# State-space stage: which states' products run on TensorE, GpSimd and VectorE

## The chip, the core and the metric

One core of a Trainium2 chip runs the whole program once. The metric is the device time of one execution in microseconds; the kernel before takes 3049.25 us, the median of three runs (3046.94 to 3053.98). The core has five instruction streams that meet only at semaphores: PE (TensorE), DVE (VectorE), ACT (ScalarE), POOL (GpSimd) and SP, which issues the DMAs. Each runs its own instructions in the order in which the program lists them.

## The reference, cut to what matters

The program is a network of twelve sublayers on an activation of 32 x 64 rows of 256 columns. The change is in the eleventh, a selective state space with 512 channels and 16 states:

```python
xz = jnp.einsum('bld,ed->ble', x, W_in)
xp, z = jnp.split(xz, 2, axis=-1)
xc = silu(causal 4-tap convolution of xp)
Bm, Cm = 16 columns each of xc @ W_x.T
delta = softplus(dt @ W_dt.T + b_dt)
dA = jnp.exp(delta[..., None] * -jnp.exp(A_log))
dBx = delta[..., None] * Bm[:, :, None, :] * xc[..., None]
h = dA_t * h + dBx_t                       # over the 64 steps of a row
y = jnp.einsum('bles,bls->ble', hs, Cm) + xc * Dp
y = y * silu(z)
return jnp.einsum('ble,de->bld', y, W_out)
```

## The kernel before, in words

`state_space(k)` first makes xc, z, delta and the rows of Bm and Cm (the block named `ssp_`), and then runs the loop over the states (the block named `ssm_`). Channels lie on partitions, four tiles of 128 (E4 = 4), and time on the free axis. The loop takes eight **passes** (NC2 = 8) of 256 time columns, and in each pass sixteen **states** s, so that one operand of one state is 128 x 1024 numbers. n = 16 * pass + s counts the 128 states in a row. In a pass every state goes through five steps:

- **decay**: ACT writes exp(delta * A) by four ACTIVATE (L3465).
- **B product** u * Bm, where u = delta * xc: one product of 128 x 1024 on POOL (L3502, into `drive`), or, for the states in `B_ON_TENSOR`, `driven(n)` on PE (L3396): eight matmuls, 16 rows of the profile, of the turned u (`uT`) with a diagonal matrix that ACT fills from the column of Bm (`diagonal`, L3442). Such a state's decay goes to `drive` in SBUF and its B product to the PSUM slot; for the others it is the other way round.
- **scan** h = dA * h + dBx: one TENSOR_TENSOR_SCAN on DVE (L3532 or L3534).
- **C product** h * Cm: on POOL for the states in `on_gpsimd` (`weigh`, L3492), on DVE for the rest (L3539).
- **total**: `total(n)` on PE adds the product to `p_y` in PSUM (L3412, two matmuls, four rows).

Below, a state is called a **G state** where its C product is POOL's and a **V state** where it is DVE's, and D(s), T(s) stand for `driven` and `total` of state s. All states whose B product is PE's are G states, before and after.

What sets the order: the DVE loop takes the states in turn, and after state 2 it does `gate` of the pass before (z * p_y, L3513, which waits for all sixteen totals), after state 9 `add_out` (L3517). PE's loop lists in iteration n: `driven(n+2)` if that state is PE's, then `total(n-2)`, after T(4) `project_out` of the pass before (L3377), and in iterations 9 and 11 of a pass `turn` of the next pass's u (L3386). T(0) adds eight matmuls with `diag` (L3406) and waits for the gate, since `p_y` has one buffer. D(s) waits until the PSUM slot of state s-2 is free: after its scan if that is a G state, after its C product if it is a V state. ACT's loop takes the decays in turn; a decay that goes to PSUM has the same wait for state s-2. After the decays of states 11 and 13 ACT copies the turned u (`turned`, L3449), and so waits for PE's `turn`. POOL's loop lists in iteration n: the B product of n, after that of state 7 `begin` of the next pass (L3482 and L3486), then the C product of n-2. `drive` has four buffers, `weighed` five, the PSUM slot `p_h` two. SP loads the rows of Bm and Cm for the next pass in four parts (`load_bc`, L3078).

Of the kernel before, what the change touches and what calls it, by code (L numbers as in the profile page):

```python
# [3023 lines left out]

B_ON_TENSOR = (1, 4, 7, 10, 14)
BC_ROWS = [(m, s) for part in range(4) for m in "BC" for s in range(4 * part, 4 * part + 4) if m == "C" or s not in B_ON_TENSOR]
BC_PARTS = [0] + [sum(s < 4 * part for _, s in BC_ROWS) for part in range(1, 5)]


def state_space(k):
# [9 lines left out]
    ROWS, PARTS = BC_ROWS, BC_PARTS  # L3042
    on_tensor = B_ON_TENSOR

# [6 lines left out]
    with ExitStack() as ctx:  # L3051
# [280 lines left out]
        def tiles(ap):  # L3332
            return ap.rearrange("p (e t) -> p e t", e=E4)

        on_gpsimd = (1, 2, 4, 7, 8, 10, 12, 14)
        NT_, NG = len(on_tensor), len(on_gpsimd)
        NP, NV = N - NT_, N - NG
        TOTAL = NC2 * N
# [210 lines left out]
def build(nc, dram, out):  # L3549
# [4 lines left out]
    with ctx:  # L3554
# [46 lines left out]
        for stage in SUBLAYERS[9:]:  # L3601
            stage(k)


SUBLAYERS = [cross_attention_wide, gated_scan, moe_top2, cross_attention_1, self_attention, lora_moe, cross_attention_2, time_mixing, gated_fp8,
              cross_attention_3, state_space, moe_top3]


# [3 lines left out]
def lay_out(i):  # L3612
# [128 lines left out]

    order = [16 * (m == "C") + n for m, n in BC_ROWS] + [n for n in B_ON_TENSOR]
    d[L + "W_bcT"] = c(w_bc[:, order])
# [23 lines left out]
```

## Time and profile before

| | before |
|---|---|
| median of 3 runs | 3049.25 us (3046.94 to 3053.98) |
| the profiled execution, its time | 3051.77 us |
| the profiled execution, its span | 3050.0 us |
| mean granted TensorE clock | 0.968 |
| state loop, first scan to last `add_out` | 2357.65 to 2763.11 us of the span |
| one undisturbed pass, gate to gate | 48.09 us |

A pass is best read from one `gate` row of DVE (L3513) to the next: 2419.90, 2469.23, 2520.28, 2568.40, 2616.49, 2664.58, 2713.96 and, after the last pass, 2757.38 us. The pass from 2616.49 is taken as the pattern; the one before it has the same length. In a timeline row the first number is the start, the second the time from its start to its end (to the end of the last one, where several are merged), and the brackets give idle time of that engine ahead of it and what ended it. A PSUM result is visible to the next engine a little after the row's end. Since DVE's instructions overlap at their ends, a scan's 2.27 us is 2.19 us from start to start.

### The profile page before, as it was taken

How to read it: one execution, taken by the hardware profiler on the slowest of the kernel's cores; microseconds unless marked ns; L12 is line 12 of the kernel's file. 1: busy time of each engine (PE TensorE's matmuls, PEld its weight loads, DVE VectorE, ACT ScalarE, POOL GpSimd, SP SyncE). 2: the span in 40 equal slices, each digit the busy share in tenths (PEclk: the TensorE clock that was granted, in tenths of full speed). 3: DMA queues.
4: the chain of work that ended last, by engine and by line, in shares of the span. 5: the costliest groups of instructions: out<-in, count | busy, mean ns of one | idle time of the engine just before them, and what ended most of it. 6: DMA issues, size and time to landing. Idle time of an engine off the chain costs nothing. (4 is left out here: it accounts for less than half of the span.)

```text
span 3050.0 us, 51289 instructions
## 1 busy us (share of the span) xinstructions
PE 2726.3 (89%) x19376; PEld 1712.3 (56%) x19376; DVE 1881.7 (62%) x2536; ACT 1395.4 (46%) x2672; POOL 1042.4 (34%) x884
## 2 busy tenths in 40 slices
PE   7999987999989898899989877679988899899899
PEld 5999953466556647433346533236643555554687
DVE  3666646222258737434468689867855999996342
ACT  3233344122257647322256654646767656653123
POOL 1222300133135524000036400015611899991562
PEclk9999999999999999999999988899999999999999
DMA  4000005111210000200000000000011121113224
GB/s 159 21 28 21 17 7 176 62 47 45 69 33 2 9 16 2 86 1 0 9 14 2 16 0 0 1 23 2 2 42 38 59 81 69 71 47 114 63 88 148
DMA packets 77017, 128.94 MB, mean 42 GB/s; under 512 B 12112, under 2 KB 54737, under 8 KB 76305
## 3 DMA queue, kind: packets, MB, share of 16 engines
q1 hardware_dynamic: 67888, 101.78, 10.1%
q0 software_dynamic: 8928, 24.39, 2.6%
q8 instruction: 138, 2.26, 0.3%
q14 instruction: 63, 0.51, 0.1%
HBM read 107.40 MB, written 18.74 MB: 41 GB/s over the span
## 5 line engine op out<-in xcount | busy, mean ns | idle before, releaser
L3502 POOL TENSOR_TENSOR h<-ssm_u,ss_bc 128x1024 f32<-128x1024 f32 x88 | 205.8, 2360 | 0.1
L3465 ACT ACTIVATE ssm_p_h<-ss_delta,ss_decay 128x256 f32<-128x256 f32 x352 | 146.6, 464 | 126.8 <-DVE ctxT L3539 85.3
L3412 PE MATMUL ssm_p_y<-ctxT,ident 128*128 128x512 f32 x412 | 188.8, 598 | 0.0
L684 POOL TENSOR_TENSOR xw_prob<-xw_prob,xw_rsum 128x512 f32<-128x512 f32 x64 | 65.3, 1041 | 257.5 <-DVE xw_rsum L633 257.5
L3534 DVE TENSOR_TENSOR_SCAN ssm_p_h<-ssm_p_h,h 128x1024 f32<-128x1024 f32 x64 | 145.8, 2279 | 8.9 <-ACT ssm_p_h L3465 6.8
L3492 POOL TENSOR_TENSOR ctxT<-ctxT,ss_bc 128x1024 f32<-128x1024 f32 x50 | 117.6, 2359 | 21.8 <-DVE ctxT L3532 21.8
L3412 PEld LDWEIGHTS ssm_p_y<-ctxT,ident 128*128 128x128 f32 x412 | 77.2, 194 | 80.3 <-issue 79.4
L3396 PE MATMUL ssm_p_h<-ssm_b_diagonal,ssm_uT 128*128 128x128 f32 x640 | 86.2, 292 | 39.9 <-DVE ctxT L3539 20.6
L515 PE MATMUL xw_p_q<-h,xw_m_h 128*128 (+1 forms) x1024 | 118.6, 277 | 1.3 <-PEq L60 1.3
L515 PEld LDWEIGHTS xw_p_q<-h,xw_m_h 128*128 128x128 f32 x1024 | 115.5, 192 | 6.7 <-issue 6.7
L523 PE MATMUL xw_p_q<-xw_u,xw_vo_h 128*128 128x128 f32 x1024 | 117.1, 275 | 1.2 <-ACT xw_u L587 1.2
L3396 PEld LDWEIGHTS ssm_p_h<-ssm_b_diagonal,ssm_uT 128*128 128x128 f32 x640 | 81.2, 204 | 63.2 <-issue 54.4
L523 PEld LDWEIGHTS xw_p_q<-xw_u,xw_vo_h 128*128 128x128 f32 x1024 | 115.6, 192 | 1.6 <-ACT xw_u L587 1.6
L617 DVE TENSOR_TENSOR xw_prob<-xw_p_s,xw_mask_bias 128x512 f32<-128x512 f32 x64 | 43.5, 680 | 117.3 <-PE xw_p_s L534 110.3
L2499 ACT ACTIVATE lmm_hidden<-lmm_p_h,vecs 128x512 f32<-128x512 f32 x64 | 43.6, 687 | 156.6 <-PE lmm_p_h L2459 108.1
L1232 DVE TENSOR_TENSOR L0f_hidden<-L0f_silu,L0b_p_u 128x512 f32<-128x512 f32 x39 | 26.8, 688 | 124.7 <-PE L0b_p_u L1167 124.7
L2528 DVE TENSOR_TENSOR lmm_hidden<-lmm_hidden,lm_weights 128x512 f32<-128x512 f32 x64 | 44.1, 689 | 90.1 <-ACT lmm_hidden L2499 90.1
L1866 POOL MEMSET L3x_vx<- 128x1024 f32 x1 | 1.0, 952 | 271.4 <-POOLq L60 271.4
L1892 POOL TENSOR_TENSOR L2x_prob<-L2x_prob,L2x_rsum 128x896 f32<-128x896 f32 x64 | 65.4, 1044 | 73.5 <-DVE L2x_rsum L1829 73.5
L1892 POOL TENSOR_TENSOR L1x_prob<-L1x_prob,L1x_rsum 128x896 f32<-128x896 f32 x64 | 65.4, 1044 | 73.4 <-DVE L1x_rsum L1829 73.4
L1892 POOL TENSOR_TENSOR L3x_prob<-L3x_prob,L3x_rsum 128x896 f32<-128x896 f32 x64 | 65.4, 1044 | 73.3 <-DVE L3x_rsum L1829 73.3
L1866 POOL MEMSET L2x_vx<- 128x1024 f32 x1 | 1.0, 957 | 261.6 <-POOLq L60 261.6
(878 smaller groups left out, 7198.8 us busy)
## 6 DMA issues: line engine op xcount, KB each, us to landing
ss_bc<-ss_bc_rows SPq DMA_DIRECT2D x24, 896.0 KB, 4.3
xw_ctx_rows<-in_ctx_rows SPq DMA_DIRECT2D x32, 256.0 KB, 2.6
ss_bc<-ss_bc_rows SPq DMA_DIRECT2D x8, 768.0 KB, 4.1
L3f_rows<-L3f_rows_out SPq DMA_DIRECT2D x16, 384.0 KB, 4.2
L0f_wg<-in_L_ffn_gate SPq DMA_DIRECT2D x9, 512.0 KB, 9.8
L0f_wu<-in_L_ffn_up SPq DMA_DIRECT2D x9, 512.0 KB, 9.7
L0f_wd<-in_L_ffn_down SPq DMA_DIRECT2D x9, 512.0 KB, 9.7
L0f_rows<-L0f_rows_out SPq DMA_DIRECT2D x16, 256.0 KB, 4.0
```

Of the source, the lines that this page charges most:

```text
L515: mm = pe.matmul(p_q5[:, q % 2, h % 4 // 2, :, h % 2, :], m_h[:, h, a, :], k.h[:, a, ts(i, P)], start=h % 4 == 0 and a == 0, stop=a == H2 ...
L523: mm = pe.matmul(p_q[:, 1, ts(o, P)], vo_h[:, h, ts(o, P)], us[:, h, :], start=h == 0 and o == 0, stop=h == NH - 1, skip_group_check=True)
L684: g.tensor_tensor(prob[:, n % 2, part, :], prob[:, n % 2, part, :], bcast(rsum[:, 1, part], 2, S2), ALU.mult).then_inc(sem["normed"], 1)
L1892: scaled = g.tensor_tensor(prob[:, m % 4, :, :, s0:s1], prob[:, m % 4, :, :, s0:s1], bcast(rsum[:, 1, m % 4, seg, :, :], 3, s1 - s0), ALU. ...
L2499: act.activation(hh[:, m % 2, j, :], p_h[:, m % 2, :], ACT.Gelu_apprx_tanh, bias=bias1[:, m:m + 1]).then_inc(sem["gelued"], 1)
L2528: v.tensor_tensor(hh[:, m % 2, j, :], hh[:, m % 2, j, :], wb[:, j, ts(c, CH)], ALU.mult).then_inc(sem["weighed"], 1)
L3396: mm = pe.matmul(p_h[:, n % 2, e * CT + b * P:e * CT + b * P + P], uT[:, c % 2, b, ts(e, P)], db[:, i, b, :], start=True, stop=True, skip_ ...
L3412: mm = pe.matmul(p_y[:, 2 * half:2 * half + 2, :].rearrange("p e t -> p (e t)"), k.ident[:, :], weighed[n % RING_W][:, ts(half, CH)], star ...
L3465: i = act.activation(out[:, ts(e, CT)], delta[:, e, ts(c, CT)], ACT.Exp, scale=decay[:, E4 * s + e:E4 * s + e + 1])
L3492: g.tensor_tensor(tiles(weighed[n % RING_W]), tiles(weighed[n % RING_W]), bcast(bcs[:, row_c(s), :], 1, E4), ALU.mult).then_inc(sem["weigh ...
L3502: g.tensor_tensor(tiles(drive[n % RING]), u[:, c % 2, :, :], bcast(bcs[:, row_b(s), :], 1, E4), ALU.mult).then_inc(sem["driven_g"], 1)
L3534: v.tensor_tensor_scan(slot, factor, term, 0.0, ALU.mult, ALU.add).then_inc(sem["scanned"], 1)
```

## The change

The list of states whose B product is PE's goes from (1, 4, 7, 10, 14) to (1, 3, 6, 9, 11, 14), and the list of states whose C product is POOL's from (1, 2, 4, 7, 8, 10, 12, 14) to (1, 3, 4, 6, 8, 9, 11, 12, 14). Everything else follows from the two lists: the order of the columns of the weight that makes Bm and Cm, the number of rows that `load_bc` brings, the number of diagonals, and who waits for whom.

```diff
-B_ON_TENSOR = (1, 4, 7, 10, 14)
+B_ON_TENSOR = (1, 3, 6, 9, 11, 14)
...
-        on_gpsimd = (1, 2, 4, 7, 8, 10, 12, 14)
+        on_gpsimd = (1, 3, 4, 6, 8, 9, 11, 12, 14)
```

Written out over one pass, T for a state whose B product is PE's (and C product POOL's), G for one with both products on POOL, V for one with its B product on POOL and its C product on DVE:

```
state    0 1 2 3 4 5 6 7 8 9 10 11 12 13 14 15
before   V T G V T V V T G V T  V  G  V  T  V
after    V T V T G V T V G T V  T  G  V  T  V
```

## Rows read from the trace of the kernel before

**Rows 1.** Stretch: length, busy us (instructions) of PE, PEld, DVE, ACT, POOL; granted clock, DMA
```profile
2616.49:2664.58 48.09, 43.41 (x176) 26.21 (x176) 46.78 (x27) 30.43 (x77) 46.62 (x22) 1.00 0.20 75
```

**Rows 2.** Timeline of DVE in the pattern pass: gate, states 3 to 6, 10, 12
```profile
2616.49 1.20 DVE L3513 TENSOR_TENSOR ss_z<-ss_z,ssm_p_y 128x1024 f32<-128x1024 f32 x1
2617.60 2.29 DVE L3534 TENSOR_TENSOR_SCAN ssm_p_h<-ssm_p_h,h 128x1024 f32<-128x1024 f32 x1
...
2621.07 2.28 DVE L3532 TENSOR_TENSOR_SCAN ssm_weighed<-h,ssm_p_h 128x1024 f32<-128x1024 f32 x1
2623.26 2.27 DVE L3534 TENSOR_TENSOR_SCAN ssm_p_h<-ssm_p_h,h 128x1024 f32<-128x1024 f32 x1
...
2626.71 2.29 DVE L3534 TENSOR_TENSOR_SCAN ssm_p_h<-ssm_p_h,h 128x1024 f32<-128x1024 f32 x1
...
2638.00 0.68 DVE L3517 TENSOR_TENSOR x<-x,ssm_p_o 128x512 f32<-128x512 f32 x1
2639.45 2.29 DVE L3532 TENSOR_TENSOR_SCAN ctxT<-h,ssm_p_h 128x1024 f32<-128x1024 f32 x1 [0.77 <-issue]
...
2645.45 2.29 DVE L3532 TENSOR_TENSOR_SCAN ctxT<-ssm_p_h,h 128x1024 f32<-128x1024 f32 x1 [0.27 <-ACT ssm_p_h L3465]
```

**Rows 3.** Timeline of PE in the pattern pass
```profile
2616.72 2.02 PE L3396 MATMUL ssm_p_h<-ssm_b_diagonal,ssm_uT 128*128 128x128 f32 x16 [0.66 <-DVE ctxT L3532]
2618.58 1.89 PE L3406 MATMUL ssm_p_y<-ss_xc,ss_diag 128*128 128x256 f32 x8
2620.31 5.31 PE L3412 MATMUL ssm_p_y<-ctxT,ident 128*128 128x512 f32 x12
...
2632.24 3.62 PE L3377 MATMUL ssm_p_o<-ss_z,ss_w_out 128*128 128x256 f32 x16
2635.69 1.88 PE L3412 MATMUL ssm_p_y<-ctxT,ident 128*128 128x512 f32 x4
2637.41 1.95 PE L3396 MATMUL ssm_p_h<-ssm_b_diagonal,ssm_uT 128*128 128x128 f32 x16
2639.19 3.60 PE L3412 MATMUL ssm_p_y<-ctxT,ident 128*128 128x512 f32 x8
2642.63 0.60 PE L3386 MATMUL ssm_p_t<-ident,ssm_u 128*128 128x128 f32 x4
```

**Rows 4.** Timeline of ACT in the pattern pass: copy of u, decays 12 and 13
```profile
2643.26 0.59 ACT L3449 COPY ssm_uT<-ssm_p_t 128x512 f32<-128x512 f32 x1 [3.42 <-PE ssm_p_t L3386]
2643.74 3.27 ACT L3465 ACTIVATE ssm_p_h<-ss_delta,ss_decay 128x256 f32<-128x256 f32 x8
```

**Rows 5.** Timeline of POOL: `begin`, B products of 8 and 9, then the next
```profile
2626.05 2.37 POOL L3482 TENSOR_TENSOR ssm_u<-ss_delta,ss_xc 128x1024 f32<-128x1024 f32 x1
...
2628.68 4.67 POOL L3502 TENSOR_TENSOR h<-ssm_u,ss_bc 128x1024 f32<-128x1024 f32 x2
2633.31 4.68 POOL L3492 TENSOR_TENSOR ctxT<-ctxT,ss_bc 128x1024 f32<-128x1024 f32 x2
```

**Rows 6.** First pass: diagonals, first D(1), first C product
```profile
2353.03 3.03 ACT L3442 ACTIVATE ssm_b_diagonal<-ident,ss_bT 128x128 f32<-128x128 f32 x10
...
2360.89 0.59 ACT L3449 COPY ssm_uT<-ssm_p_t 128x512 f32<-128x512 f32 x1 [3.27 <-PE ssm_p_t L3386]
...
2369.94 4.66 POOL L3492 TENSOR_TENSOR ctxT<-ctxT,ss_bc 128x1024 f32<-128x1024 f32 x2 [8.59 <-DVE ctxT L3532]
```

**Rows 7.** Last pass: D(14), last totals on PE, gate on DVE
```profile
2745.02 2.02 PE L3396 MATMUL ssm_p_h<-ssm_b_diagonal,ssm_uT 128*128 128x128 f32 x16 [1.30 <-DVE ssm_weighed L3532]
...
2757.38 1.22 DVE L3513 TENSOR_TENSOR ss_z<-ss_z,ssm_p_y 128x1024 f32<-128x1024 f32 x1 [3.42 <-PE ssm_p_y L3412]
```

**Rows 8.** PE: D(1) in two passes; one stretch, columns as in rows 1
```profile
2608.88 2.02 PE L3396 MATMUL ssm_p_h<-ssm_b_diagonal,ssm_uT 128*128 128x128 f32 x16 [1.91 <-DVE ssm_weighed L3539]
...
2460.38 3.48 PE L3396 MATMUL ssm_p_h<-ssm_b_diagonal,ssm_uT 128*128 128x128 f32 x16 [1.91 <-DVE ctxT L3539]
...
2462.00:2464.00 2.00, 2.00 (x10) 1.99 (x10) 1.71 (x3) 0.21 (x1) 2.00 (x2) 0.50 0.91 369
```

## The prediction

> **What bounds the kernel now.** The chain of waits on the page ends in the stage behind the state loop and says nothing about it, so I read the loop by stretches first. In an undisturbed pass of 48.09 us DVE is busy 46.78, POOL 46.62 and PE 43.41 us [rows 1]: two engines are full and a third nearly so, and a busy share can't say which of them sets the time. That is read from DVE's gaps. DVE's timeline [rows 2] gives a G state 2.19 us from start to start (state 4), a V state 3.45 (state 5), the gate 1.11 and `add_out` 0.68. Eight of each kind are 17.52 + 27.60, with gate and `add_out` 46.91. The pass has two more things: 0.77 us of idle ahead of state 10 and 0.27 ahead of state 12; the remaining 0.14 is rounding.
>
> Whose are the gaps? The first is labelled only "issue", so I go to PE [rows 3]. There `project_out` takes 3.45 us (2632.24 to 2635.69), a total 1.72 (2635.69 to 2637.41), D(10) 1.78 (2637.41 to 2639.19), and they lie without a gap: D(10) starts because T(5) has ended, not because its slot came free. The scan of state 10 starts 2.04 us after D(10) does. So the 0.77 us is PE's backlog. So is the 0.27: `turn` starts at 2642.63 behind T(7), ACT copies at 2643.26 after 3.42 us of waiting and only then takes decay 12 [rows 4], and the scan of 12 starts 2.82 us after `turn` did. DVE is the bound, but PE touches it twice in each pass, with no slack left.
>
> **The change part by part.**
>
> *DVE.* One V state becomes a G state: 9 x 2.19 + 7 x 3.45 + 1.79 = 45.65, a saving of 1.26 us a pass.
>
> *POOL.* B products 11 to 10, C products 8 to 9: nineteen before and after. From 2628.68 to 2633.31 two take 4.63, so 2.315 each, and `begin` takes 2.63 (2626.05 to 2628.68) [rows 5]: 46.6 us a pass, as now. A C product on POOL costs what a B product costs; the change frees DVE, not POOL.
>
> *PE.* One more D, 1.78 us a pass: 45.2 busy. What counts is where the D's stand. Before, D(4) runs beside the gate (2616.72, the gate at 2616.49), and between gate and D(10) lie one more D, six totals and the projection. I walk the new order from the start of a gate, in us, by the durations above.
> - T(0) waits for the gate: the gate row is 1.20 long, and I add an estimated hand-over of 0.1. The eight `diag` matmuls take 1.73 (2618.58 to 2620.31). Then PE has work without end: T(0) done at 4.75, T(1) 6.47, D(6) 8.25 (its slot is free at about 5.7), T(2), T(3), T(4) 13.41, projection 16.86, and only now D(9). Scan 9 can start 2.04 later, at **18.90**.
> - DVE gets there after gate, 3, 4, 5, 6, 7, 8: 1.11 + 4 x 2.19 + 2 x 3.45 = 16.77. **Idle 2.13**, where 0.77 stood. Before, DVE had 1.11 + 4 x 3.45 + 3 x 2.19 + 0.68 = 22.2 us from the gate to scan 10; now it has 16.8 to scan 9, and PE's list up to that D is shorter only by T(5) and by the part of D(4) that lay past the gate.
> - D(9) ends at 18.64, T(5) 20.36, T(6) 22.08, D(11) 23.86, T(7) 25.58, then `turn`; with the 2.82 above, scan 12 starts at **28.40**. DVE wants it at 18.90 + 2.19 + 0.68 + 3.45 + 2.19 = 27.41. **Idle 0.99** for 0.27. It grows because a new D stands ahead of `turn`, and because state 11, which has the decay ahead of it, is now a 2.19 us state.
> - Scan 13 at 30.59 (ACT has two diagonals between decays 12 and 13, and is ready at the same moment), 14, 15, 0 and 1: scan 1 starts at 43.13. D(3) needs its slot, 2.29 + 0.15 later (the 0.15 again an estimated hand-over; at 0 to 0.3 each, these two move a pass by under 0.3), and stands in front of T(15) in PE's list: D(3) 45.57 to 47.43 (1.86 after a wait, as 2616.72 to 2618.58), T(15) 1.88, so the gate at **49.35**; DVE wants it at 48.77. **Idle 0.58** where none stood: before, D(4) came behind T(15).
>
> A pass is 45.65 + 2.13 + 0.99 + 0.58 = 49.35, **1.26 us longer** than 48.09. POOL on the same clock: C(1) starts when scan 1 ends, 3.9 before the gate; C(1), B(4), B(5), C(3) (from 3.4, when scan 3 ends), C(4), B(7), `begin`, B(8) is done at 15.3, where DVE wants scan 8 at 14.6. This 0.7 costs nothing, since DVE would then wait for D(9) until 18.90; if D(9) were early, it would be the next limit. POOL's other operations come in time, with 2.7 us of idle a pass.
>
> *First pass.* Twelve diagonals for ten ahead of the first decay, 0.30 each [rows 6]: +0.6, hidden, since ACT later waits 3.27 us for `turn`; without that cover +0.6. From the first C product at 2369.94 POOL has sixteen products and one `begin` up to B(15): 2369.94 + 37.04 + 2.63 = 2409.6, and DVE follows it. Then scans 15, 0, 1, 2 and 0.58 of idle: 3 x 3.45 + 2.19 + 0.58, so the first gate at 2422.7 for 2419.90: **+2.8**.
>
> *Last pass.* No `begin`, no `turn`: scan 12 at 27.41 from the gate, D(14) at 29.85, 1.86, six totals of 1.72, and 0.18 as now between PE's row and the gate [rows 7] (2745.02 + 1.86 + 10.32 = 2757.20): 42.2 for 43.42: **-1.2**.
>
> *SP.* The quarters of the rows for Bm and Cm have 6, 7, 6, 7 rows for 7, 6, 7, 7, asked for when their states are weighed and needed some twelve states later; no wait for them stands in the trace, so nothing, and at most a stall of its own if they were ever late.
>
> *Sum.* 2.8 + 6 x 1.26 - 1.2 = **+9.2 us**, on the profiled execution (3051.77, span 3050.0) 3061.0, on the median 3049.25 + 9.2 = **3058.4**.
>
> **What the clock adds.** The same D(1) after the same idle of 1.91 us took 2.02 us in one pass and 3.48 in another, and in the stretch behind the longer one the granted clock is 0.50, the lower level of 1.2 GHz [rows 8]. By the gate times the six passes between the first and the last gate of this kind lasted 49.33, 51.05, 48.12, 48.09, 48.09, 49.38: 5.5 us over six undisturbed ones, some four falls at about 1.3 each. I forecast as many after: PE's idle gap ahead of D(1) is 2.1 by the walk. The bounds are none (5.5 less) and one in each pass (7 x 1.3 = 9.1, 3.6 more).
>
> **The rivals.**
> 1. *DVE alone decides, and the change pays.* If the D's ran in DVE's shade, 1.26 x 8 = 10.1 us go: 3039. The mechanism's place is D(9): it decides from the point at which PE reaches D(9) 2.1 us earlier than I walk, for instance if the projection did not stand in front. For it: DVE and POOL are the fullest engines [rows 1]. Against: the gap ahead of state 10 shows PE as late already [rows 2, 3], and the walk adds work there. The Trainium skill (Perfetto Trace Analysis, Identifying the Most-Contended Engine) says to take the engine with the highest occupancy as the bottleneck and improve it first; by that rule DVE it is, and the time is this rival's. It exempts TensorE from being judged by busy share, which is the engine I hold against it.
> 2. *The clock stays up.* PE has more work and no D(4)- and D(7)-like waits in mid-pass; if no fall remains, 9.2 - 5.5 = +3.7: 3053. For it: three of six passes had none at all or nearly so. Against: the gap ahead of D(1) is as long as now. The Trainium skill (TensorE: Matmul & The Clock Gate, What's actually happening) says the throttled level is the default and activity releases it, with a monitor whose window runs free of the kernel; the two D(1) of [rows 8] agree with a fall that depends on where the gap lies, and the rule by itself leans to this rival.
> 3. *The clock falls in every pass*, and PE, now on the path from D(3) to `turn`, passes each on: 9.2 + 3.6 = 12.8: 3062.
> 4. *It cancels.* The walk overstates PE (hand-overs shorter, one of the three gaps covers another): 45.65 + 2.4 a pass is 48.05, no change: about 3050. That the change does not do what it says can be excluded for the counts, but "nine states on GpSimd" takes no work from DVE that POOL has room for beyond its idle time of 1.5 us a pass [rows 1].
>
> **How the numbers follow.** Forecast 0.54 (own range 3054 to 3063), rival 1 0.13, rival 2 0.12, rival 3 0.13, rival 4 0.08. A measurement tells some 0.2%, 6.1 us, from no change. Faster by more: rival 1, 0.13. Within: rivals 2 and 4 and 0.07 of the forecast, 0.27. Slower: 0.60. The range leaves out rival 1 and the top of rival 3: 3048 to 3065. I take 3058.4.
>
> **What would show it.** Right: DVE's busy time down to some 45.6 a pass, and yet gates 49.3 us apart; ahead of scan 9 about 2 us of idle released by D(9) (or split with some 0.7 ahead of scan 8, released by POOL); about 1 us ahead of scan 12, released by ACT behind the copy of u; about 0.6 ahead of the gate, released by T(15); PE without a gap from T(0) to `turn`. Wrong: gates under 48 us apart, a gap ahead of scan 9 under 1 us, or scans that wait for B products through the whole pass, which would make POOL the limit and not PE.

## The result and the profile after

| | before | after |
|---|---|---|
| median | 3049.27 us | 3061.84 us (3057.61 to 3062.27, 6 runs) |
| ratio, 95% interval | | 1.0034 [1.0021, 1.0047] |
| the profiled execution, its time | 3051.77 us | 3062.08 us |
| undisturbed pass, gate to gate | 48.09 us | 49.50 us |
| DVE busy in it | 46.78 us | 45.81 us |

The change makes the kernel 0.34% slower. VectorE has about a microsecond less to do in each pass (45.81 us for 46.78), and the pass is 1.41 us longer.

The stretch view of the kernel after, from gate to gate, has the columns of [rows 1]: an undisturbed pass and the last one, then a stretch of the first pass in which the clock is down.

```profile
2628.83:2678.33 49.50, 45.23 (x192) 28.00 (x192) 45.81 (x26) 30.93 (x79) 46.58 (x22) 1.00 0.18 70
2727.84:2770.00 42.16, 40.30 (x152) 23.70 (x152) 36.62 (x20) 19.51 (x48) 35.65 (x16) 1.00 0.00 0
2419.00:2421.00 2.00, 2.00 (x11) 2.00 (x10) 1.97 (x2) 0.00 (x0) 1.89 (x1) 0.50 0.69 280
```

PE is 1.8 us busier than in [rows 1], DVE 1.0 less, POOL the same. No engine is full any more, and still the pass is longer: the time is in waits. They stand in DVE's timeline of the same pass, which answers [rows 2]: gate, states 8 and 9, `add_out` and state 10, states 12, 15, 0 and 1, and the next gate.

```profile
2628.83 1.22 DVE L3513 TENSOR_TENSOR ss_z<-ss_z,ssm_p_y 128x1024 f32<-128x1024 f32 x1 [0.48 <-PE ssm_p_y L3412]
...
2644.32 2.29 DVE L3532 TENSOR_TENSOR_SCAN ctxT<-ssm_p_h,h 128x1024 f32<-128x1024 f32 x1 [0.81 <-POOL h L3502]
2647.80 2.29 DVE L3532 TENSOR_TENSOR_SCAN ssm_weighed<-h,ssm_p_h 128x1024 f32<-128x1024 f32 x1 [1.18 <-PE ssm_p_h L3396]
2650.00 0.66 DVE L3517 TENSOR_TENSOR x<-x,ssm_p_o 128x512 f32<-128x512 f32 x1
2650.58 2.29 DVE L3534 TENSOR_TENSOR_SCAN ssm_p_h<-ssm_p_h,h 128x1024 f32<-128x1024 f32 x1
...
2657.30 2.29 DVE L3532 TENSOR_TENSOR_SCAN ctxT<-ssm_p_h,h 128x1024 f32<-128x1024 f32 x1 [0.98 <-ACT ssm_p_h L3465]
...
2665.18 2.30 DVE L3534 TENSOR_TENSOR_SCAN ssm_p_h<-ssm_p_h,h 128x1024 f32<-128x1024 f32 x1
...
2668.66 2.29 DVE L3534 TENSOR_TENSOR_SCAN ssm_p_h<-ssm_p_h,h 128x1024 f32<-128x1024 f32 x1
...
2672.12 2.28 DVE L3532 TENSOR_TENSOR_SCAN ctxT<-h,ssm_p_h 128x1024 f32<-128x1024 f32 x1
...
2678.33 1.22 DVE L3513 TENSOR_TENSOR ss_z<-ss_z,ssm_p_y 128x1024 f32<-128x1024 f32 x1 [0.48 <-PE ssm_p_y L3412]
```

The waits are 0.81 + 1.18 + 0.98 + 0.48 = 3.45 us, where [rows 2] have 1.04. PE's timeline, which answers [rows 3], shows the walked order: the projection, D(9) behind it without a gap, D(11), then `turn`, and at the end D(3) ahead of T(15).

```profile
2630.10 1.99 PE L3406 MATMUL ssm_p_y<-ss_xc,ss_diag 128*128 128x256 f32 x8 [1.31 <-DVE ss_z L3513]
...
2642.30 3.62 PE L3377 MATMUL ssm_p_o<-ss_z,ss_w_out 128*128 128x256 f32 x16
2645.76 1.95 PE L3396 MATMUL ssm_p_h<-ssm_b_diagonal,ssm_uT 128*128 128x128 f32 x16
...
2650.98 1.95 PE L3396 MATMUL ssm_p_h<-ssm_b_diagonal,ssm_uT 128*128 128x128 f32 x16
...
2654.48 0.60 PE L3386 MATMUL ssm_p_t<-ident,ssm_u 128*128 128x128 f32 x4
...
2674.55 2.02 PE L3396 MATMUL ssm_p_h<-ssm_b_diagonal,ssm_uT 128*128 128x128 f32 x16 [0.20 <-DVE ctxT L3532]
2676.41 1.88 PE L3412 MATMUL ssm_p_y<-ctxT,ident 128*128 128x512 f32 x4
```

D(9) starts 16.93 us after the gate (16.86 in the walk), scan 9 at 18.97 (18.90), scan 12 at 28.47 (28.40). So far the prediction reads like the trace. What it overlooked is in POOL's timeline of the pass: C(1), C(3), the pair B(15) and B(0), and the next C(1).

```profile
2624.98 2.35 POOL L3492 TENSOR_TENSOR ctxT<-ctxT,ss_bc 128x1024 f32<-128x1024 f32 x1 [2.47 <-DVE ctxT L3532]
...
2632.32 2.35 POOL L3492 TENSOR_TENSOR ctxT<-ctxT,ss_bc 128x1024 f32<-128x1024 f32 x1 [0.37 <-DVE ctxT L3532]
...
2662.72 4.67 POOL L3502 TENSOR_TENSOR h<-ssm_u,ss_bc 128x1024 f32<-128x1024 f32 x2
...
2674.48 2.35 POOL L3492 TENSOR_TENSOR ctxT<-ctxT,ss_bc 128x1024 f32<-128x1024 f32 x1 [2.46 <-DVE ctxT L3532]
```

POOL is idle for 2.46 us ahead of C(1), which looks like slack. It is not. From C(1) at 2624.98 POOL has sixteen products of 2.315, one `begin` of 2.61 (from 2639.26 to 2641.87) and 0.37 of waiting: 40.02, so B(15) is done at 2665.00. Scan 15 starts at 2665.18. C(1) needs scan 1, and scan 1 comes behind the whole of states 15 and 0: 2672.12 + 2.28, and C(1) starts at 2674.48. The round from C(1) to C(1) is 49.50 us; it closes over the states 15, 0 and 1 on DVE. So two rounds of the same length run through this pass, PE's (gate, list up to D(9) and `turn`, D(3), T(15), gate) and POOL's. Whether both hold it, and what each alone would give, is for the experiments.

### The profile page after: what moved, and what is told of

It is laid out like the page before. It is cut to its first block and busy times, and to the rows that moved or that the text cites. A ratio compares the mean times of both kernels' runs of the same rounds, so it can differ in the third digit from the quotient of the medians.

```text
span 3060.3 us, 51553 instructions
## 1 busy us (share of the span) xinstructions
PE 2737.4 (89%) x19504; PEld 1724.9 (56%) x19504; DVE 1873.3 (61%) x2528; ACT 1399.4 (46%) x2688; POOL 1042.1 (34%) x884
## 3 DMA queue, kind: packets, MB, share of 16 engines
q8 instruction: 139, 2.28, 0.3%
## 5 line engine op out<-in xcount | busy, mean ns | idle before, releaser
L3465 ACT ACTIVATE ssm_p_h<-ss_delta,ss_decay 128x256 f32<-128x256 f32 x320 | 133.6, 463 | 121.6 <-DVE ctxT L3539 64.5
L3502 POOL TENSOR_TENSOR h<-ssm_u,ss_bc 128x1024 f32<-128x1024 f32 x80 | 187.5, 2358 | 0.0
L3492 POOL TENSOR_TENSOR ctxT<-ctxT,ss_bc 128x1024 f32<-128x1024 f32 x57 | 133.9, 2358 | 32.8 <-DVE ctxT L3532 32.6
L3534 DVE TENSOR_TENSOR_SCAN ssm_p_h<-ssm_p_h,h 128x1024 f32<-128x1024 f32 x56 | 127.8, 2283 | 9.4 <-ACT ssm_p_h L3465 7.4
L3396 PE MATMUL ssm_p_h<-ssm_b_diagonal,ssm_uT 128*128 128x128 f32 x768 | 98.7, 284 | 28.8 <-DVE ctxT L3539 15.9
L3396 PEld LDWEIGHTS ssm_p_h<-ssm_b_diagonal,ssm_uT 128*128 128x128 f32 x768 | 94.6, 197 | 51.4 <-issue 49.5
L3532 DVE TENSOR_TENSOR_SCAN ctxT<-h,ssm_p_h 128x1024 f32<-128x1024 f32 x39 | 88.9, 2280 | 14.7 <-PE ssm_p_h L3396 12.6
L1892 POOL TENSOR_TENSOR L2x_prob<-L2x_prob,L2x_rsum 128x896 f32<-128x896 f32 x64 | 65.4, 1044 | 73.4 <-DVE L2x_rsum L1829 73.4
L1892 POOL TENSOR_TENSOR L3x_prob<-L3x_prob,L3x_rsum 128x896 f32<-128x896 f32 x64 | 65.4, 1044 | 73.3 <-DVE L3x_rsum L1829 73.3
```

The source lines that it names most:

```text
L1892: scaled = g.tensor_tensor(prob[:, m % 4, :, :, s0:s1], prob[:, m % 4, :, :, s0:s1], bcast(rsum[:, 1, m % 4, seg, :, :], 3, s1 - s0), ALU. ...
L3396: mm = pe.matmul(p_h[:, n % 2, e * CT + b * P:e * CT + b * P + P], uT[:, c % 2, b, ts(e, P)], db[:, i, b, :], start=True, stop=True, skip_ ...
L3465: i = act.activation(out[:, ts(e, CT)], delta[:, e, ts(c, CT)], ACT.Exp, scale=decay[:, E4 * s + e:E4 * s + e + 1])
L3492: g.tensor_tensor(tiles(weighed[n % RING_W]), tiles(weighed[n % RING_W]), bcast(bcs[:, row_c(s), :], 1, E4), ALU.mult).then_inc(sem["weigh ...
L3502: g.tensor_tensor(tiles(drive[n % RING]), u[:, c % 2, :, :], bcast(bcs[:, row_b(s), :], 1, E4), ALU.mult).then_inc(sem["driven_g"], 1)
L3532: v.tensor_tensor_scan(weighed[n % RING_W], factor, term, 0.0, ALU.mult, ALU.add).then_inc(sem["scanned"], 1)
```

## The experiments

The first four runs (`a_pe`, `a_pool`, `a_both`, `b_pe`) stood against the kernel before at 3048.84 us on one chip, the other four against 3050.25 on another. "Pass" is the undisturbed pass, from gate to gate.

**Is it PE's list?** `a_pe` is the kernel after with three moves on PE: the projection behind T(12) in place of T(4) (and `add_out` a pass later), `turn` ahead of D(11), D(3) behind T(15).

```diff
-                if n + 2 < TOTAL and (n + 2) % N in on_tensor:
+                if n + 2 < TOTAL and (n + 2) % N in on_tensor and (n + 2) % N != 3:
                     driven(n + 2)
...
-                    if (n - LAG) % N == 4 and n >= N:
+                    if (n - LAG) % N == 12 and n >= N + LAG:
...
-                if n < TOTAL - N and n % N in (9, 11):
-                    turn(n // N + 1, (n % N - 9) // 2)
+                if n + 2 < TOTAL and (n + 2) % N == 3:
+                    driven(n + 2)
+                if n < TOTAL - N and n % N in (8, 10):
+                    turn(n // N + 1, (n % N - 8) // 2)
...
-                if c >= 1 and s == 9:
-                    add_out(c - 1)
+                if c >= 2 and s == 1:
+                    add_out(c - 2)
...
```

> The changed kernel with PE's list alone rearranged: projection after T(12) and its add_out a pass later, the turn of u before D(11), D(3) behind T(15). Theory PE (the forecast's: PE's list alone makes the pass 49.5 us): the three gaps of DVE go, a pass falls to about 46.9, the time to 3061.8 - 6 x 2.6 = 3046. Theory POOL (POOL's round alone: from C(1) to B(15) sixteen products and begin, 39.7 us, then scans 15, 0 and 1 before the next C(1), 9.3): no change of the pass, 49.5, 3062. Theory of two rounds (both within half a us of each other): 49.0 to 49.1, the gaps move ahead of scans that wait for B products, 3058 to 3060.

Measured: 3057.83 us, ratio 1.0030 [1.0018, 1.0041], pass 49.51. DVE's timeline of one pass, states 8, 12 and 15 (a fourth wait, 0.18, stands ahead of 10):

```profile
2591.27 2.29 DVE L3534 TENSOR_TENSOR_SCAN ctxT<-ssm_p_h,h 128x1024 f32<-128x1024 f32 x1 [0.81 <-POOL h L3504]
...
2602.86 2.29 DVE L3534 TENSOR_TENSOR_SCAN ctxT<-ssm_p_h,h 128x1024 f32<-128x1024 f32 x1 [1.19 <-POOL h L3504]
...
2612.13 2.30 DVE L3536 TENSOR_TENSOR_SCAN ssm_p_h<-ssm_p_h,h 128x1024 f32<-128x1024 f32 x1 [1.20 <-POOL h L3504]
```

PE's timeline, D(9) of that pass, 14.82 us after its gate at 2575.78:

```profile
2590.60 2.02 PE L3396 MATMUL ssm_p_h<-ssm_b_diagonal,ssm_uT 128*128 128x128 f32 x16 [1.20 <-DVE ctxT L3541]
```

POOL's timeline, the C(1) behind it:

```profile
2621.43 2.36 POOL L3494 TENSOR_TENSOR ctxT<-ctxT,ss_bc 128x1024 f32<-128x1024 f32 x1 [2.45 <-DVE ctxT L3534]
```

Every wait on PE or ACT is gone, and the pass is the same to a hundredth: 3.4 us of waiting came back under POOL's name. PE alone is not the cause. D(9) was 2.0 us earlier than in the walk, as rival 1 of the prediction asks, and its gain did not come. By its pass this run alone would read like theory POOL: theory of two rounds expected 49.0 to 49.1.

**Is it POOL's?** `a_pool` moves only `begin`, the work of 2.63 us with which POOL prepares the next pass, from behind B(7) to behind B(2). C(1), and all of POOL's round, then no longer have it ahead of B(8) to B(15).

```diff
             def begin(c):
+                g.wait_ge(sem["driven_g"], NP * (c - 1))
...
-                if s == 7 and c + 1 < NC2:
+                if s == 2 and c + 1 < NC2:
```

> The changed kernel with begin of the next pass moved on POOL from behind B(7) to behind B(2), where POOL idles 2.46 us before C(1); nothing else. Theory PE: the pass stays at 49.4, only the first pass loses 2.6 us since POOL waits there anyway: 3059. Theory POOL: POOL's round shrinks by 2.6, the pass falls to 46.8, 3061.8 - 6 x 2.7 - 2.6 = 3043. Two rounds: as theory PE, 3059; the gap ahead of scan 8 goes and the one ahead of scan 9 grows to 2.0.

Measured: 3059.28 us, 1.0032 [1.0021, 1.0043], pass 49.43. DVE's timeline, the gate and states 9 and 12:

```profile
2619.84 1.22 DVE L3514 TENSOR_TENSOR ss_z<-ss_z,ssm_p_y 128x1024 f32<-128x1024 f32 x1 [0.48 <-PE ssm_p_y L3412]
...
2638.81 2.29 DVE L3533 TENSOR_TENSOR_SCAN ssm_weighed<-h,ssm_p_h 128x1024 f32<-128x1024 f32 x1 [2.09 <-ACT ssm_p_h L3465]
...
2648.31 2.29 DVE L3533 TENSOR_TENSOR_SCAN ctxT<-ssm_p_h,h 128x1024 f32<-128x1024 f32 x1 [0.98 <-ACT ssm_p_h L3465]
```

PE's timeline, D(9) of the same pass:

```profile
2636.77 1.95 PE L3396 MATMUL ssm_p_h<-ssm_b_diagonal,ssm_uT 128*128 128x128 f32 x16
```

No wait on POOL is left, and the pass is as long as ever. This is the walk of the prediction in pure form: 2.09, 0.98 and 0.48 of waiting for 2.13, 0.99 and 0.58, and a pass of 49.43 for 49.35. The label ahead of scan 9 says ACT, but D(9) starts 2.04 us before the scan, the same distance as from D(10) to scan 10 in [rows 2, 3], so I read that wait as PE's. ACT's timeline of `a_pool` bears this out: decay 9, the one that scan 9 reads, was done at 2634.47, 4.3 us ahead of the scan.

```profile
2632.78 1.69 ACT L3465 ACTIVATE h<-ss_delta,ss_decay 128x256 f32<-128x256 f32 x4
```

**Both at once.** `a_both` has the edits of `a_pe` and of `a_pool`.

> Both rearrangements together. Two rounds: only now the pass falls, to POOL's 19 products and begin, 46.7 to 47.0; 3061.8 - 6 x 2.6 - 2.6 - 1 = 3043. Theory PE: the same as a_pe but for the first pass, 3043 against 3046. Theory POOL: the same as a_pool, 3043.

Measured: **3037.11 us, 0.9964 [0.9951, 0.9978]**, pass 46.89: faster than both kernels, and 6 us below the expected 3043. The profiled execution, at 3042.5 us, is the slowest of the six. The stretch view of one pass:

```profile
2567.42:2614.32 46.90, 44.77 (x194) 28.23 (x194) 45.59 (x27) 31.07 (x78) 46.56 (x22) 1.00 0.20 73
```

DVE's timeline, the one wait that is left, ahead of 15:

```profile
2601.14 2.30 DVE L3537 TENSOR_TENSOR_SCAN ssm_p_h<-ssm_p_h,h 128x1024 f32<-128x1024 f32 x1 [1.01 <-POOL h L3505]
```

POOL's timeline, C(1), and the pair C(3) and C(4):

```profile
2563.68 2.35 POOL L3495 TENSOR_TENSOR ctxT<-ctxT,ss_bc 128x1024 f32<-128x1024 f32 x1
...
2570.91 4.67 POOL L3495 TENSOR_TENSOR ctxT<-ctxT,ss_bc 128x1024 f32<-128x1024 f32 x2 [0.25 <-DVE ctxT L3535]
```

Moves that are worth 0.0 and 0.1 us a pass alone are worth 2.6 together: that is what two rounds of one length do. C(1) no longer waits, POOL is busy 46.56 of 46.90, and now it is the bound.

**The same moves on the kernel before.** `b_pe` is the kernel before with the projection and `turn` moved as in `a_pe` (D(3) does not exist there), `b_both` has `begin` moved too.

> The kernel before with its projection after T(12), add_out a pass later, and the turn of u in iterations 8 and 10. If PE's backlog makes the gaps of 0.77 and 0.27 us, both go, the pass falls from 48.09 to 47.05, which is DVE's own work, and the time to 3049.3 - 6 x 1.04 = 3043. If something else makes them (POOL's B(10) and B(12)), the pass stays at 48.1 and the time at 3049.

> The kernel before (its own two lists) with both rearrangements, PE's (projection after T(12), turn in iterations 8 and 10) and POOL's (begin behind B(2)). Two rounds: with both gone the pass is DVE's own work, 47.05 us for 48.09, 6 x 1.04 less, and some 1 to 2 us less in the first pass: 3041. Against a_both (46.89 a pass) that leaves 0.16 a pass to the lists themselves. If the lists were worth the 1.26 us a pass of DVE work that they take away, b_both would be slower than a_both by 10 us, 3047.

Measured: `b_pe` 3050.18 us, 1.0002 [0.9991, 1.0014], pass 48.25; `b_both` 3046.29, 0.9987 [0.9977, 0.9998], pass 47.60. The 47.05 that was expected if PE's backlog alone made the two gaps came in neither; `b_pe` had no change, which was expected if something else made them. DVE's timeline of `b_pe`, state 13:

```profile
2593.14 2.30 DVE L3534 TENSOR_TENSOR_SCAN ssm_p_h<-ssm_p_h,h 128x1024 f32<-128x1024 f32 x1 [1.19 <-POOL h L3502]
```

POOL's timeline of `b_pe`, C(1) and C(2):

```profile
2608.07 2.35 POOL L3492 TENSOR_TENSOR ctxT<-ctxT,ss_bc 128x1024 f32<-128x1024 f32 x1 [1.15 <-DVE ctxT L3532]
2610.85 2.37 POOL L3492 TENSOR_TENSOR ctxT<-ctxT,ss_bc 128x1024 f32<-128x1024 f32 x1 [0.42 <-DVE ctxT L3532]
```

DVE's timeline of `b_both`, state 13:

```profile
2639.02 2.30 DVE L3535 TENSOR_TENSOR_SCAN ssm_p_h<-ssm_p_h,h 128x1024 f32<-128x1024 f32 x1 [0.62 <-POOL h L3503]
```

The 0.77 and 0.27 of [rows 2] are gone and a 1.19 released by POOL stands in their place: the kernel before has POOL's round too. It is 48.25 in `b_pe`, of which some 0.4 is C(2)'s wait for `add_out` in its new place ahead of scan 2 (state 2 is a G state in this kernel); without it I estimate 47.8 (48.25 less 0.42), right behind the 48.09 of the pass. No run has it so. So "DVE is the bound, but PE touches it" was half of the truth about the kernel before: taking PE's 1.04 us away could by this estimate bring 0.3 there, and brought nothing. With the same moves on both sides, the two lists of the change are worth 47.60 - 46.89 = 0.71 us a pass, not the 1.26 that DVE gives up: POOL, with nineteen products on either side, stands in the way, fully in `a_both` and with the 0.62 above in `b_both`. The medians of the two lie 9.2 us apart, near the 10 that was expected if the lists were worth 1.26. They can't decide it: the runs are from different chips, and the intervals of their ratios, 0.9964 and 0.9987, reach 0.0010 to 0.0014 to either side. Between the profiled executions the loops differ by 4.8 us: 3.5 in the six passes, 4.0 in the last one, and 2.8 the other way in the first.

**One list at a time.** `b_list` changes only the list of B products on PE: PE gets a D more, POOL a product less, DVE nothing. `c_list` changes only the list of C products: DVE gives up one, POOL gets one more. Each also makes states that neither kernel has, with the B product on PE and the C product on DVE: 3, 6, 9 and 11 in `b_list`, 7 and 10 in `c_list`. What that alone costs was not tried.

```diff
 b_list, against the kernel after
-        on_gpsimd = (1, 3, 4, 6, 8, 9, 11, 12, 14)
+        on_gpsimd = (1, 2, 4, 7, 8, 10, 12, 14)
```
```diff
 c_list, against the kernel before
-        on_gpsimd = (1, 2, 4, 7, 8, 10, 12, 14)
+        on_gpsimd = (1, 3, 4, 6, 8, 9, 11, 12, 14)
```

> Only the first list changed: B products of states 1, 3, 6, 9, 11, 14 on PE, C products of POOL as before. DVE's work as before (46.9 a pass), POOL one B product fewer (18 products and begin, 44.3). Theory PE, and two rounds: PE's list is the changed kernel's, so D(9), D(11) ahead of turn and D(3) ahead of T(15) are late again; by the walk gaps of 0.9, 0.2 and 1.8, a pass of 49.8, 3062 or more. Theory POOL: POOL's round has one product fewer and falls below DVE's work, the pass is 47 to 48.1, 3042 to 3049.

> Only the second list changed: C products of nine states on POOL, B products of PE as before (states 1, 4, 7, 10, 14). POOL has 20 products and begin, 48.9 us a pass by itself; DVE 45.65. Theory POOL, and two rounds: a pass of 49.0 to 49.4, scans waiting for B products in each, 3055 to 3058. Theory PE: PE's list is the old one, with a gap of some 1.5 us ahead of scan 10, a pass of 47.5, 3046.

Measured: `b_list` 3070.53 us, 1.0071 [1.0053, 1.0088], passes of 50.62 and 51.80 in turn; `c_list` 3072.66, 1.0071 [1.0054, 1.0089], pass 51.22. The stretch view of `b_list`, two passes:

```profile
2577.24:2629.04 51.80, 47.09 (x192) 29.58 (x192) 47.11 (x26) 31.57 (x81) 45.03 (x21) 0.97 0.18 66
2629.04:2679.66 50.62, 45.70 (x192) 27.88 (x192) 47.02 (x27) 30.30 (x77) 43.63 (x21) 1.00 0.18 68
```

DVE's timeline of `b_list`, the gate that begins the longer one:

```profile
2577.24 1.22 DVE L3513 TENSOR_TENSOR ss_z<-ss_z,ssm_p_y 128x1024 f32<-128x1024 f32 x1 [1.75 <-PE ssm_p_y L3412]
```

PE's timeline of `b_list`, D(1) at its end:

```profile
2618.41 3.61 PE L3396 MATMUL ssm_p_h<-ssm_b_diagonal,ssm_uT 128*128 128x128 f32 x16 [1.92 <-DVE ssm_weighed L3539]
```

The stretch view of `c_list`, one pass:

```profile
2582.49:2633.71 51.22, 45.19 (x176) 27.20 (x176) 46.01 (x26) 30.54 (x78) 48.85 (x23) 0.97 0.18 69
```

DVE's timeline of `c_list`, state 9:

```profile
2602.62 2.29 DVE L3532 TENSOR_TENSOR_SCAN ctxT<-ssm_p_h,h 128x1024 f32<-128x1024 f32 x1 [2.34 <-POOL h L3502]
```

Both ran slower than expected, by 0.8 to 2.2 us a pass. In `b_list` POOL has a product less to do, no wait on DVE is released by POOL, and the pass is longer still: the gates wait 1.75 and 2.46 for PE's last totals. The extra D lengthens PE's round; that it is the whole of it isn't shown. In `c_list` PE has no extra D, and a POOL of 48.85 busy us holds the pass up ahead of 8, 9 and 15 (0.62, 2.34, 1.19; another 0.73 ahead of 12 is labelled "issue"). Each half of the change costs more alone (2.5 to 3.7 and 3.1 us a pass) than both together (1.41), and I take it that the other half gives back what it took: the B product that PE takes makes room on POOL for the C product. About 2.4 us of 51.22 in `c_list` lie beyond POOL's busy time, in round and clock (0.97); how they divide was not tried.

**Which of PE's three moves?** `a_proj` is `a_both` without the moves of `turn` and of D(3): only the projection (with `add_out`) and `begin`.

> The changed kernel with begin behind B(2) and, of PE's three moves, the projection alone. If the projection is the part of PE's list that makes D(9) late, the gap of 2.0 ahead of scan 9 goes and those of 0.98 (turn behind D(11)) and about 0.5 (D(3) ahead of T(15)) stay: a pass of 47.3 to 48.1, 3043 to 3048. If the new D products are late by themselves, the gap ahead of scan 9 stays: 49.4, 3059.

Measured: 3048.83 us, 0.9999 [0.9988, 1.0009], pass 48.28, 0.2 above what was expected of the projection. DVE's timeline, state 12 and the gate:

```profile
2594.45 2.29 DVE L3533 TENSOR_TENSOR_SCAN ctxT<-ssm_p_h,h 128x1024 f32<-128x1024 f32 x1 [1.58 <-ACT ssm_p_h L3465]
...
2616.27 1.22 DVE L3514 TENSOR_TENSOR ss_z<-ss_z,ssm_p_y 128x1024 f32<-128x1024 f32 x1 [0.55 <-PE ssm_p_y L3412]
```

The wait ahead of 9 is gone, the one ahead of 12 has grown from 0.98 to 1.58, the gate's is the same. The projection ahead of D(9) is worth 49.43 - 48.28 = 1.15 us a pass, `turn` and D(3) together 48.28 - 46.89 = 1.39. The walk had 2.13 for the first and 0.99 + 0.58 for the others; of the first, 0.6 comes back ahead of 12, since the scans reach it earlier and `turn` is late for them, and some 0.3 in small pieces.

## Why the prediction was right, and where it was not

- **Time**: 3058.4 forecast, 3061.84 measured; +12.6 on the median and +10.3 on the profiled execution, for +9.2. Of the +10.3, 3.75 arose ahead of the loop and -2.3 behind it, in code that is the same in both kernels; the loop itself gained 8.9. I take these outer differences for scatter: the kernel before ranges over 13 us in the runs beside the experiments. On the median the rise of 12.6 is rival 3's 12.8 almost to the digit; that is luck, since the clock did not fall in every pass.
- **Pass**: 49.35 forecast, 49.50 measured. The gaps ahead of 8 and 9 are 1.99 together (2.13), ahead of 12 0.98 (0.99), ahead of the gate 0.48 (0.58). The split of the first, with some 0.7 on POOL ahead of scan 8, came as written.
- **Small readings**: `add_out` takes 0.58 us from start to start (2650.00 to 2650.58), not the 0.68 of its row, so 0.24 and not 0.14 is left over in the pass before, most of it overlap that DVE loses at each wait. The walk's T(15) ends at 49.31, and the gate at 49.35 has 0.04 more without a reason given. The two estimated hand-overs, 0.1 and 0.15, measured 0.05 (gate to `diag`) and 0.15 (scan 1 to D(3)). Together this moves the walked pass by less than 0.1.
- **ACT's and SP's terms at nothing**: the two more diagonals (ACT: 3.61 us for 3.03) make the first scan 0.58 us later, counted from the join of delta (DVE's last row of delta, L3296). It is covered, as forecast, since scan 1 waits for D(1) in either kernel. D(1) is 0.6 later too, from another cause: PE's filling matmuls ahead of the first `turn` took 9.25 us for 8.64, because the granted clock rose later. From 2358.75 to 2359.75 it was 0.50, and 1.00 before at the same distance from their start (2355 to 2356). No wait for the rows of Bm and Cm appeared on DVE.
- **First pass**: +4.74 for +2.8, counted from the join of delta. 0.6 of it is that start, and 1.2 is the clock again at the end of the pass: I had left the clock out of this term. D(1) behind an idle PE took 3.65 us, the granted clock around it being 0.50 (the lower of the two levels, 1.2 GHz) in the stretch row above. Scan 1 waited 0.43 for it, and the gate 1.15, where an undisturbed pass has 0.48. PE's timeline of after, D(1) at the end of the first pass:

```profile
2417.77 3.65 PE L3396 MATMUL ssm_p_h<-ssm_b_diagonal,ssm_uT 128*128 128x128 f32 x16 [3.37 <-DVE ctxT L3539]
```

DVE's timeline of after, the gate behind that pass:

```profile
2428.39 1.22 DVE L3513 TENSOR_TENSOR ss_z<-ss_z,ssm_p_y 128x1024 f32<-128x1024 f32 x1 [1.15 <-PE ssm_p_y L3412]
```

- **Six passes**: +5.4 for +7.6, because 6 x 1.41 = 8.5 of undisturbed growth met fewer falls of the clock: two passes of 50.72 (2.4 us over), where before had 5.5 us over. I had forecast as many falls as before; that lay between the forecast and rival 2. The Trainium skill (TensorE: Matmul & The Clock Gate, What's actually happening) has throttled as the default and activity as what releases it; that a PE that is 1.8 us busier fell less often agrees, but one profiled execution of each kernel does not show why. Busy time alone does not sort them: `b_pe` and `b_both`, with PE at the 43.41 us of the kernel before, fell in none of the six passes, and `b_list`, with 45.70 in its shorter passes, fell in three of the six. It stays open.
- **Last pass**: 42.18 for 42.2, -1.24 for -1.2.
- **Rivals**: 1 is false, and for more than I said: I let it decide from the point at which PE reaches D(9) 2.1 us earlier. `a_pe` reaches it within 0.1 us and gains nothing. The Trainium skill (Perfetto Trace Analysis, Identifying the Most-Contended Engine) would have DVE improved first as the fullest engine; here DVE was relieved and the time rose 0.34%. Rivals 3 and 4 did not happen.

**The step that failed** is the sentence that POOL's other operations come in time, "with 2.7 us of idle a pass". For the first pass I did add POOL's work up to B(15) and the scans behind it; for the six others I stopped at B(8) and took POOL's idle for slack. The same sum from C(1) gives 40.0 to B(15) and 9.4 to the next C(1), 49.4: the very pass that PE's walk gave. The number was right because PE's round alone gives it (49.43 in `a_pool`), and by luck the round that I had not walked was no longer; the cause as I put it, PE without POOL, was half of it. Asked what moving the projection brings, the prediction would have said some 1.4 us a pass, its 2.13 less the 0.7 that it saw on POOL ahead of scan 8. All three of PE's moves together brought none.

## What to carry to other kernels

When several engines are nearly full, walk the round of each of them through the others until it closes on itself; idle time ahead of an instruction that waits for a chain that the same engine feeds is part of the round and not slack. Two rounds of one length hide each other: each repair alone measures as nothing, and only both together show what they are worth (0.0, 0.1, and 2.6 us a pass). Work that is in no hurry (a projection, the preparation of the next pass) belongs behind what the next scans wait for in each in-order list. Here these places were worth 2.6 us a pass with the new lists and 0.5 with the old ones, and they decided what the choice of engine was worth: it cost 1.41 without them and gained 0.71 with them.

## What was not expected of the hardware

In every other pass of `b_list`, D(1) behind an idle of 1.92 us ran at the lower level (3.61 us for 16 rows; the granted clock was 0.50 from 2619 to 2621). In the others, behind the same code and the same idle, it took 2.02 us, as in [rows 8]. Passes of one fixed order so alternated between two lengths, 50.62 and 51.80.
